# One column of the gather split differently over two DMA queues, and the per-edge data in one transfer

### Which function is being tuned?

```python
h = relu(layernorm(x))
Qv = h @ W_Q.T;  Ku = h @ W_K.T
score = einsum('md,md->m', Qv[dst], Ku[src]) / sqrt(128) * exp(-edge_weight)
# rank of each edge among its target's edges by score; keep = rank < 16
w = where(keep, exp(score - segment_max(score)), 0)
alpha = w / segment_sum(w)[dst]
agg = segment_sum(alpha[:, None] * (h[src] @ W_msg.T), dst)
out = x + relu(h @ W_self.T + agg)
```

### What was edited?

Tile 14 is now fetched by rows in every third block from block 18 on (28 blocks instead of 21), over three steps: SyncE takes 32, 28 and 28 rows, ScalarE 16, 12 and 12, so each load of row numbers begins at a multiple of four numbers (16 bytes). Five instead of four of ScalarE's rows go ahead of its copies in all steps but the first of a share. The three per-edge arrays lie in neighbouring rows of META and come with one DMA into MR, now 18 partitions by 384, which TensorE turns with three transposes into the same columns of PSUM as before. SyncE loads the first-edge numbers of four blocks at once.

```diff
-    EVERY = 4
-    FROM = 19
-    BYSP = 22
-    BYACT = -(-(128 - EVERY * BYSP) // EVERY)
-    HEAD = 4
+    AT_ONCE = 4
+    EVERY = 3
+    FROM = 18
+    BYSP = [0, 32, 60, 88]
+    BYACT = [88, 104, 116, 128]
+    HEAD = 5
...
-        MR = [sb(f"MR{q}", [128, 128]) for q in range(NM)]
+        MR = [sb(f"MR{q}", [T, 3 * 128]) for q in range(NM)]
...
             def meta(b):
                 q = b % NM
                 PA.wait(eng, b - NM, "mT")
-                begins[b] = r = first_edge(mybir.EngineType.SP, b)
-                for k in (0, 2, 3):
-                    eng.dma_start(MR[q][32 * k:32 * k + T, :],
-                                  META[k, bass.ds(r, CAP)].rearrange("(t e) -> t e", e=128)).then_inc(s_mr[q], 16)
+                if b not in begins:
+                    n = AT_ONCE if b > LEAD + 2 and b % AT_ONCE == 0 else 1
+                    for k, r in enumerate(nc.values_load_multi_w_load_instructions(
+                            alrow[0:1, b:b + n], engines=[mybir.EngineType.SP], min_val=0, max_val=M,
+                            skip_runtime_bounds_check_because="a count of the M targets, rounded down")[1]):
+                        begins[b + k] = r
+                eng.dma_start(MR[q][:, :].rearrange("t (k e) -> t k e", k=3),
+                              META[0:3, bass.ds(begins[b], CAP)].rearrange("k (t e) -> t k e", e=128)).then_inc(s_mr[q], 16)
...
-                r = first_edge(mybir.EngineType.SP, b)
+                r = begins[b]
...
-                lo, hi = BYSP * k, min(BYSP * (k + 1), 128)
+                lo, hi = BYSP[k], BYSP[k + 1]
...
-                    lo = BYSP * EVERY + BYACT * k
-                    hi = min(lo + BYACT, 128)
+                    lo, hi = BYACT[k], BYACT[k + 1]
...
             def prep_a(b):
                 q = b % NM
-                eng.wait_ge(s_mr[q], 48 * (b // NM + 1))
+                eng.wait_ge(s_mr[q], 16 * (b // NM + 1))
                 VA.wait(eng, b - 1, "D01")
-                PA.mark(eng.transpose(pA, MR[q][:, :], ident[:, :]), b, "mT")
+                for k, at in enumerate((0, 64, 96)):
+                    last = eng.transpose(pA[:, at:at + T], MR[q][:, k * 128:(k + 1) * 128], ident[0:T, 0:T])
+                PA.mark(last, b, "mT")
```

More of the change, by code:

```diff
@@ L379, in fetch @@
         def fetch(e, v):
-            for k in (0, 1, 3):
-                last = e.dma_start(FM[:, k:k + 1], META[k, bass.ds(v["e0"], 128)].rearrange("(p a) -> p a", a=1),
+            for k, row in ((0, 0), (1, 3), (3, 2)):
+                last = e.dma_start(FM[:, k:k + 1], META[row, bass.ds(v["e0"], 128)].rearrange("(p a) -> p a", a=1),
                                    allow_slow_non_contiguous=True).then_inc(s_fl, 16)
@@ L593, in _ @@
             for b in range(2):
-                eng.wait_ge(s_mr[b], 48)
+                eng.wait_ge(s_mr[b], 16)
             for c in range(1, NCH):
@@ L620, in _ @@
             for p, q in RUNS:
-                eng.dma_start(META[1, 0:M].rearrange("(p r) -> p r", r=RUN)[p:q, :], rawd[p:q, 1:]).then_inc(s_late, 16)
+                eng.dma_start(META[3, 0:M].rearrange("(p r) -> p r", r=RUN)[p:q, :], rawd[p:q, 1:]).then_inc(s_late, 16)
             for p, q in RUNS:
@@ L1110, in _ @@
             AS.wait(eng, "dec")
-            put(3, dec)
+            put(2, dec)
             VS.wait(eng, "pad")
@@ L1115, in _ @@
             VS.wait(eng, "slot")
-            put(2, stt[:, :])
+            put(1, stt[:, :])
             for p, q in RUNS:
```

### What does the profiler show before the change?

How to read it: one execution, slowest core, us unless ns; L and a number is a source line. 1 busy time by engine, 2 the same in 40 slices (tenths; PEclk the granted TensorE clock), 3 DMA queues, 4 the chain that set the end, 5 groups by cost and what they waited for, 6 DMA issues and landing times.

```text
span 3390.4 us, 53899 instructions
## 1 busy us (share of the span) xinstructions
PE 1428.2 (42%) x15219; PEld 1347.2 (40%) x15220; DVE 1468.5 (43%) x5025; ACT 1051.5 (31%) x3376; POOL 1465.1 (43%) x1556
## 2 busy tenths in 40 slices
PE   0235454444343544444343434344443434344445
PEld 0135353444343434344343434333443434344345
DVE  5345354444343434343443434343443434344444
ACT  3443232333232332223232323223232323233233
POOL 6434444333534444444435344444444353444432
PEclk9867666777666767676676767676666676676767
DMA  7412121111111111111111111111111111111110
GB/s 220 122 47 66 52 61 58 57 55 58 55 57 55 59 52 61 52 60 51 61 57 55 57 55 57 53 61 51 59 59 55 57 55 56 54 60 52 60 49 27
DMA packets 125529, 207.23 MB, mean 61 GB/s; under 512 B 34705, under 2 KB 81086, under 8 KB 125016
## 3 DMA queue, kind: packets, MB, share of 16 engines
q0 software_dynamic: 49440, 101.43, 10.4%
q1 hardware_dynamic: 73479, 99.04, 9.0%
q10 hardware_dynamic: 2306, 3.28, 0.3%
HBM read 187.03 MB, written 17.25 MB: 60 GB/s over the span
## 4 chain that ended last, share of the span: by engine, by line
another core or an unknown queue 34%; PE 27%; issue 21%; ACT 7%; DVE 6%; ACTq 4%; DMA 0%; SPq 0%; DVEq 0%
PE pU L1359 10%; PE pS L1366 5%; ACT OT L1183 4%; PE pT L1334 4%; ACTq L317 3%; PE pT L1323 3%; PE pG L1323 2%; PE pS L1323 1%; DVE X L954 1%; DVE s L959 1%; PE pU L1352 1%; ACTq L1195 1%; DVE st L811 1%; DVE D L852 0%
## 5 line engine op out<-in xcount | busy, mean ns | idle before, releaser
L689 POOL DMA_INDIRECT X<-H_table,idx x653 | 616.0, 943 | 807.7 <-ACT Us L1203 524.5
L1334 PE MATMUL pT<-identb,O 125*128 125x128 bf16 x1800 | 224.2, 254 | 1704.1 <-issue 948.7
L1183 ACT ACTIVATE OT<-pT 128x512 bf16<-128x512 f32 (+1 forms) x500 | 277.0, 554 | 1991.5 <-remote 1584.0
L1334 PEld LDWEIGHTS pT<-identb,O 125*128 125x128 bf16 x1800 | 135.4, 109 | 1761.3 <-issue 994.4
L1026 DVE TENSOR_REDUCE we<-pAW 128x36 f32<-128x108 f32 x100 | 27.0, 270 | 1701.1 <-PE pAW L1346 1359.3
L689 POOL DMA_INDIRECT E<-H_table,idx x431 | 406.6, 943 | 552.2 <-ACT Us L1203 396.2
L689 POOL DMA_INDIRECT Z<-H_table,idx x397 | 374.6, 943 | 492.9 <-ACT Us L1203 377.1
L1215 ACT ACTIVATE X<-OT,w 128x125 f32<-128x125 bf16 x1792 | 530.0, 386 | 30.2 <-DVE w L1033 30.2
L1323 PE MATMUL pG<-G,O 125*128 125x128 bf16 x3600 | 279.9, 233 | 0.0
L1366 PE MATMUL pS<-Dm,OT 128*128 128x145 bf16 x1800 | 242.1, 321 | 65.2 <-issue 65.1
L959 DVE TENSOR_REDUCE s<-X 128x8 f32<-128x1024 f32 x200 | 268.1, 1341 | 0.0
(11 more groups left out here) (198 smaller groups left out, 2383.2 us busy)
## 6 DMA issues: line engine op xcount, KB each, us to landing
rawi<-D_table SPq DMA_DIRECT2D x50, 576.0 KB
ewt<-D_table SPq DMA_DIRECT2D x50, 576.0 KB
X<-H_table SPq DMA_DIRECT2D x792, 0.5 KB
X<-H_table,idx POOLq DMA_INDIRECT x653
Z<-H_table SPq DMA_DIRECT2D x528, 0.5 KB
E<-H_table SPq DMA_DIRECT2D x528, 0.5 KB
E<-H_table,idx POOLq DMA_INDIRECT x431
Z<-H_table,idx POOLq DMA_INDIRECT x397
```

The source lines that it names most:

```text
L689: return eng.indirect_dma_start(out=Et[q][:, t * 128:(t + 1) * 128], out_offset=None, in_=x if b < RAW else H, in_offset=bass.IndirectOffs ...
L1183: AT.mark(eng.activation(OT[b % 3][:, q0[g]:q0[g] + GQ[g], :].rearrange("p t n -> p (t n)"), pT[:, 0:GQ[g] * 128], ACT.Copy), b, f"T{g}")
L1334: last = eng.matmul(pT[:, k * 128:(k + 1) * 128], lhsT=O[b % 3][0:NB, t * 128:(t + 1) * 128], rhs=identb[0:NB, :], start=True, stop=True)
```

### How fast was the old version?

| | |
|---|---|
| median of three runs | 3394.16 us |
| profiled execution, time / span | 3392.18 / 3390.4 us |
| busy PE / DVE / ACT / POOL | 42% / 43% / 31% / 43% |
| mean granted TensorE clock | 0.705 of full speed |
| gathers of GpSimd, from the table of h | 1481, 943 ns each |
| single-row DMAs, SyncE / ScalarE | 1848 / 840 |

### What happened to the run time?

Run time went up by 1.2%.

The changed kernel takes 3436.65 us (median of seven, 3430.30 to 3438.85) against 3395.05 us for the kernel before: the ratio is 1.0121, 95% interval 1.0107 to 1.0134. It is 41.6 us slower, where about 15 us faster was forecast.

What follows compares the result with a forecast made beforehand. No engine was busy more than half the time; each block of about 33.3 us was a chain from ScalarE's copy Us through GpSimd's gathers. Terms: -8.7 - 20 + 9 + 5 = -15 us, giving 3379 us, range 3335 to 3415.

Steps and rivals of the forecast that it cites:

- seven fewer gathers: GpSimd's batch: tile 14 fetched by rows in 28 blocks instead of 21, 1.25 us a gather, 8.7 us off the path.
- short ends: Number loads on ScalarE and SyncE: at multiples of four all near their shortest, saving each queue about 1 us every second block.
- ScalarE's sixteen rows in the first of the three steps: ScalarE's queue, first step of a share: sixteen rows at 0.37 us each, costing about 5 us in all.
- The stop behind the gathers: ScalarE and TensorE start nothing from about 1649 to 1666 us; each gather not made is worth up to 1.25 us.
- The relief of 20 us: ScalarE's and SyncE's queues: shorter number loads, mostly hidden, and one meta issue instead of three, 20 us off in all.
- The other side named in the prediction: SyncE's queue: 29 rows a block instead of 22 could set the pace, 0.5 us a block, 3430 us; slower had 0.25.
- The three transposes: TensorE: three replace one, 0.21 us plus perhaps 0.1 us for two more, times 94 blocks, 9 us added.

### Why was the prediction wrong?

**What it had right.** It said that a block is a chain from ScalarE's copy Us through GpSimd's batch of gathers, and that seven fewer gathers are 8.7 us off it. The batch did shrink so, by 0.1 us a block. It said that the loads of row numbers would come near their short ends, and they did: 1839 ns in the median for 28 or 32 numbers on SyncE, where 22 took 3273.

**The step that failed: ScalarE's sixteen rows in the first of the three steps over which a tile is fetched were priced at 0.37 us each, 5 us in all.** Sixteen rows at 0.37 us in 28 such steps are 166 us, so 5 us takes nearly all of them as hidden, and no reason is given. The rows stand in ScalarE's queue behind its copy Us, which releases the gathers, and ahead of its five copies of turned tiles. The price holds only for a time. From about 3 us after GpSimd begins a batch until about 3 us after its last gather, ScalarE's queue crawls: its instructions start in beats of 0.70 us, and a row takes 1.8 us in the median instead of 0.39. Ten rows behind Us ended before the crawl; of sixteen, 14 took 11.01 us, and four of the five copies behind them were left for after the batch. This is the main cause of the loss: rows of ScalarE's behind Us, in this step above all, push its copies into the crawl and past it, and what lies between the last gather and the next release of the gathers grew by 0.74 us a step, from 5.09 to 5.83. With ten of the sixteen rows moved ahead of Us in that step alone, the kernel took 3370.2 us where the kernel before took 3371.3, ratio 0.9991: the whole 1.21% was gone. These runs were on other chips than the result, so they are compared by ratio; the changed kernel itself was not run on them. On the chip of that run, the first step of the three over which a tile's rows are fetched averaged 33.16 us with sixteen rows behind Us (the kernel with only the other two steps mended) and 31.97 us with six; over 28 such steps that is 33 us. The two whole kernels differed by less, 14 us in the median (3384.2 and 3370.2), as the second still has seven rows behind Us in the other two steps, which were 0.3 and 0.6 us longer there.

**The same mechanism in the other two steps.** One more row of ScalarE lies behind Us there, seven instead of six. The prediction didn't price it. The first copy comes 0.4 us later, and the third, which used to be made during the crawl, mostly has to wait for its end. Whether the third copy is made in time is worth more than a microsecond: in the kernel before, the rest behind the last gather took 4.74 us where it was and 5.81 where it wasn't. In the steps other than the first, of the 72 blocks looked at, the third was made in time in 48 of 54 before and in 9 of 48 after. With that row moved ahead, and the sixteen left behind, the ratio fell from 1.0121 to 1.0034. With both repairs it was 0.9934, so the new split, with six rows behind Us everywhere, is faster than the old one, which has ten behind Us in the first of its four steps. How much of that is the split and how much the better place of the rows is not shown. On one and the same chip, that kernel took 3348.1 us, and one with sixteen, seven and seven rows behind Us and fewer rows on SyncE took 3389.6.

**The stop behind the gathers was seen, and not asked what it left over.** The prediction noted that ScalarE and TensorE start nothing from 1649 to 1666 us, and took the gather count as what sets its length. What it didn't ask is how much of the step's work is done before the stop, and so how much is left behind it: 0.74 us more in each of 84 steps, against 0.1 us won.

**The relief of 20 us from shorter loads and fewer issues has no measurement of its own.** The loads that didn't begin at a multiple of four took 4.7 us on SyncE and 2.5 on ScalarE, half of all, and fell to about 1.8 and 1.2, so on SyncE the saving was nearer three microseconds than the one that was forecast. The prediction called it mostly hidden and still put 20 us into the sum. No run undid the alignment alone, so what it was worth in the kernel's time stays open.

**The other side named in the prediction had nearly the time, 3430 us, but by another mechanism.** It had SyncE's queue set the pace. SyncE still waited for VectorE's output 80 times, 476.0 us in all; and with SyncE's rows as they were and only ScalarE's moved, the ratio fell to 0.9934. With 22 rows a step instead of 28 to 32 on SyncE (22 of the tile's 128 rows left out) the ratio fell from 1.0121 to 1.0057, so its rows do cost, and with them away the third copy was made in time in 33 steps of 72 instead of 9. Why SyncE's instructions hold up ScalarE's in the crawl is not shown.

**The three transposes** were forecast at 9 us. The per-edge part alone (one transfer, three transposes, first-edge numbers four at a time), put into the kernel before, cost about 8.5 us (ratio 1.0025). The total agrees with the term, but not its working: in the chain the transposes took 31 us instead of 15, 16 us more. That the whole came to 8.5 is in part luck, as something else in the part seems to give time back, and no run shows what.

### What carries over to other kernels?

A DMA issue has no fixed price. Read from the timeline what one costs in the stretch where it will stand, and what stands behind it on that engine. Here a row cost 0.39 us before the crawl and 1.4 us or more in it. Rows fetched by a compute engine's queue did best in its waits ahead of the point that releases the next batch of gathers: moved there, the same rows turned a loss of 1.2% into a gain of 0.7%. That needs a buffer whose last reader is done by then. And where several engines nearly stop together, count the work that is still open when they stop; one missed copy cost more than a microsecond behind the stop.

### What did the runs show of the hardware?

While GpSimd issues indirect gathers every 1.25 us, instructions of ScalarE, SyncE and TensorE mostly start in beats of about 0.70 us, two or three beats to a row of ScalarE's, and TensorE's scoring matmuls 1.4 to 2.8 us apart. Not everything is caught: at 2285.20 us of the changed kernel, within such a stretch, TensorE ran sixteen matmuls in 1.9 us. The DMAs of the core moved 54 GB/s from 1650 to 1664 us in the kernel before, where they had reached 172 GB/s from 1608 to 1612, so their bandwidth was not used up. What the engines wait for no run here shows. The Trainium skill, "Runtime: NRT & Kernel Launch", section "Instruction fetch mechanics", says that each sequencer fetches its instructions through a DMA queue of its own, mostly hidden. That would be one candidate, and it was not tried. This case's trace speaks against a wait for the packets of those queues: in 30 of 72 such stretches of the changed kernel it has no packet of the instruction queues at all.

Number loads depend on where they begin. Ten numbers from a multiple of four took ScalarE 987 to 1495 ns, from other places 2313 to 2680. For 22 numbers SyncE took 1784 to 1890 ns from a multiple of four, 81 ns a number and up, and 4656 to 5077 from other places; for 28 or 32, all from such a multiple, it took 1839 in the median, about 66 ns a number. The Trainium skill, same page and section, has about 200 ns a register even for bulk. The unaligned loads agree (4.66 us for 22, 212 ns each); the aligned ones, at 66 to 81 ns, don't, and for them the measurement decides.
